# DLRM tower: fifteen fields looked up on chip for tiles 0 and 1, five for tiles 2 to 7

**Profiler page.** The page is one execution under the profiler, slowest core; times in us unless marked ns, Lnnn a source line. Parts: engine busy times, 40 slices in busy tenths (PEclk is TensorE's granted clock), DMA queues, the critical chain, the costliest instruction groups (busy, mean ns, idle before and its releaser), DMA issues.

```text
span 850.2 us, 13645 instructions
## 1 busy us (share of the span) xinstructions
PE 801.4 (94%) x4960; PEld 706.5 (83%) x4960; DVE 560.9 (66%) x946; ACT 533.9 (63%) x1033; POOL 523.3 (62%) x550
## 2 busy tenths in 40 slices
PE   4737798999999999999999999999999999999997
PEld 3526587889898989899898989899898989898887
DVE  4986685576766666676757666675767666666641
ACT  3765675575757576675757576665757575765640
POOL 6777777777777777777777777777576670000000
PEclk9976999999999999999999999999999999999999
DMA  6403112121121212121121212121211211010000
GB/s 158 140 7 84 53 23 69 23 69 24 23 56 26 65 23 70 23 69 23 29 58 25 58 23 70 23 69 24 67 22 25 55 25 60 16 62 17 17 1 1
DMA packets 64073, 37.66 MB, mean 44 GB/s; under 512 B 48681, under 2 KB 60235, under 8 KB 63958
## 3 DMA queue, kind: packets, MB, share of 16 engines
q1 hardware_dynamic: 46598, 32.30, 13.6%
q0 software_dynamic: 17408, 4.49, 6.7%
HBM read 21.00 MB, written 15.74 MB: 43 GB/s over the span
## 4 chain that ended last, share of the span: by engine, by line
PE 83%; POOL 12%; issue 4%; ACT 0%; DVE 0%; DMA 0%; POOLq 0%
PE mps L364 16%; POOL emb L269 11%; PE zps L323 10%; PE x1ps L335 10%; PE x1ps L336 10%; PE x1ps L337 9%; PE gps L355 4%; PE gps L357 4%; PE gps L356 4%; PE mps L384 3%; PE x1ps L342 3%; PE zps L314 3%; PE mps L373 2%; PE mps L374 2%; PE x1ps L332 2%
## 5 line engine op out<-in xcount | busy, mean ns | idle before, releaser
L269 POOL DMA_INDIRECT emb<-tbl_dram,ids_all x544 | 522.6, 961 | 179.2 <-issue 164.6
L454 ACT ACTIVATE zh<-zps 128x512 fp32r<-128x512 f32 x384 | 228.5, 595 | 145.1 <-PE zps L323 144.1
L601 DVE TENSOR_TENSOR zl<-zps,zh 128x512 fp32r<-128x512 f32 x384 | 263.2, 685 | 58.7 <-ACT zps L455 58.2
L455 ACT ACTIVATE zps<-zps 128x512 f32<-128x512 f32 x384 | 228.3, 595 | 0.0
L620 DVE COPY gt<-gps 128x320 f32<-128x320 f32 x256 | 124.9, 488 | 137.4 <-PE gps L357 136.4
L323 PE MATMUL zps<-x2t,sel 80*128 80x512 f32 x384 | 172.0, 449 | 2.2 <-DVE x2t L595 1.1
L364 PE MATMUL mps<-gt,w_sb 128*128 128x128 f32 x1248 | 161.2, 275 | 0.6 <-DVE gt L620 0.6
L364 PEld LDWEIGHTS mps<-gt,w_sb 128*128 128x128 f32 x1248 | 156.6, 191 | 4.8 <-DVE gt L620 0.8
L335 PE MATMUL x1ps<-zh,w0h 128*128 128x512 f32 x384 | 153.5, 400 | 0.0
L336 PE MATMUL x1ps<-zh,w0l 128*128 128x512 f32 x384 | 152.9, 398 | 0.0
L337 PE MATMUL x1ps<-zl,w0h 128*128 128x512 f32 x384 | 151.2, 394 | 0.0
(11 more groups left out here) (74 smaller groups left out, 760.2 us busy)
## 6 DMA issues: line engine op xcount, KB each, us to landing
xrows<-x SPq DMA_DIRECT2D x16, 960.0 KB
xdiag<-xrows SPq DMA_DIRECT2D x256, 40.0 KB
emb<-tbl_dram,ids_all POOLq DMA_INDIRECT x544
wt<-w_top_dram SPq DMA_DIRECT2D x2, 512.0 KB
gt<-w_first_dram SPq DMA_DIRECT2D x1, 384.0 KB, 5.1
gt<-dense_t_dram SPq DMA_DIRECT2D x3, 128.0 KB
gt<-w_second_dram SPq DMA_DIRECT2D x1, 320.0 KB
gt<-tbl_dram SPq DMA_DIRECT2D x5, 62.5 KB
```

The lines of the kernel that those rows point to most:

```text
L269: pool.indirect_dma_start(emb[u][:, f, :], None, tables[f], bass.IndirectOffsetOnAxis(ap=ids_all[:, t, f:f + 1], axis=0)).then_inc(emb_in[ ...
L454: act.activation(zh[:, s % ZRING, :], src, ACT.Square).then_inc(zh_made, 1)
L455: act.activation(src, src, ACT.Square).then_inc(zf_made, 1)
L601: dve.tensor_tensor(zl[:, s % ZRING, :], src, zh[:, s % ZRING, :], ALU.subtract).then_inc(zl_made, 1)
```

**Starting point.**

| | us |
|---|---|
| median of three runs | 853.16 |
| lowest, highest | 851.17, 853.92 |
| the profiled execution | 852.04 |
| its span | 850.2 |

**Reference program.**

```python
e = jnp.stack([tbl_f[ids[:, f]] for f in range(39)], axis=1)   # (2048, 39, 16)
def cin(X0, weights):              # W0: (39*39, 128), W1: (39*128, 128)
    Xi, res = X0, []
    for W in weights:
        z = jnp.einsum('bmd,bnd->bdmn', X0, Xi)
        z = z.reshape(B, D, 39 * Xi.shape[1])
        Xi = jnp.einsum('bdp,po->bod', z, W)
        res.append(Xi)
    return jnp.sum(jnp.concatenate(res, axis=1), axis=-1)
h = jnp.concatenate([cin(e, [W0, W1]), dense_ctx], axis=1)
h = jnp.maximum(h @ W_top1 + b_top1, 0.0)
h = jnp.maximum(h @ W_top2 + b_top2, 0.0)
y = h @ W_top3                     # (2048, 1)
```

**Change tried.** Tables with 1,250 rows (ten fields) are kept in SBUF too, ten rows to a partition. These ten fields are looked up for tiles 0 and 1 only; the five fields with 1,000 rows for tiles 0 to 7. GpSimd so gathers 24 fields for tiles 0 and 1, 34 for tiles 2 to 7 and 39 for tiles 8 to 15 (564 gathers in place of 544). There are 20 rounds again: five of 512 columns, ten of 320 columns ahead of the first step, and the last five (tiles 4 to 7) inside the first step, as is the split of the dense weights. The tables and one-hots lie where the second layer's weights `w1_sb` go, so these are loaded once the last lookup is done. Tiles 1 to 3 are laid out from fill 18, not 14. The clearing of `xdiag` goes ahead of ScalarE's one-hots. The diff, cut to its core:

```diff
...
-FIRST_TURN = STEP - 2 * TX
-LAY_OUT = FIRST_TURN - 2
-LOOKED = (8, 20, 25, 29, 31)
-ORDER = [f for f in range(FIELDS) if f not in LOOKED] + list(LOOKED)
-GATHERED = FIELDS - len(LOOKED)
-ROWS, LSH = 1000, 3
-LW = 1 << LSH
-LH = ROWS // LW
-LT = 4
+HURRIED = 4
+SLOTS = ALL + Y_AT + 1
+TENS = (2, 10, 13, 16, 19, 22, 26, 32, 35, 37)
+EIGHTS = (8, 20, 25, 29, 31)
+BIG = [f for f in range(FIELDS) if f not in TENS + EIGHTS]
+ORDER = BIG + list(TENS) + list(EIGHTS)
+TEN_AT, EIGHT_AT = len(BIG), len(BIG) + len(TENS)
+LH, TEN, EIGHT = 125, 10, 8
+TEN_TILES, EIGHT_TILES, LT = 2, 8, 4
 LCOLS = LT * P
-LOOKS = len(LOOKED) * TILES // LT
+FIRST_JOBS, PAIR_JOBS, LAST_JOBS = len(EIGHTS), len(TENS) // 2, len(EIGHTS)
+HEAD_JOBS = FIRST_JOBS + PAIR_JOBS
+JOBS = HEAD_JOBS + LAST_JOBS
+ROUNDS = FIRST_JOBS + 2 * PAIR_JOBS + LAST_JOBS
 OHS = 3
-SLOTS = ALL + Y_AT + 1
-def dlrm_tower(nc, ids, ids_looked, pick, lanes, dense_t, tables, select, select_t, w0_first, w0_second, w1, w_top1, b_top1, w_top2, b_top2, w_top3, y):
+HOT, LOOK, LANE = 3, 4, 6
+DENSE_AT = 14
...
+        def turn_fills(t):
+            return (20, 21, 22, 23) if t < HURRIED else (16, 18, 20, 22)
+        def lay_out_fill(t):
+            return 18 if t < HURRIED else 14
...
+        def fields_gathered(t):
+            return TEN_AT if t < TEN_TILES else EIGHT_AT if t < EIGHT_TILES else FIELDS
...
+        def job_rounds(n):
+            if n < FIRST_JOBS:
+                return n, n + 1
+            if n < HEAD_JOBS:
+                return 2 * n - FIRST_JOBS, 2 * n - FIRST_JOBS + 2
+            return n + PAIR_JOBS, n + PAIR_JOBS + 1
...
             sp.dma_start(ids_all[:, 0, :], ids[0:P, :]).then_inc(ids_in[0], 16)
-            sp.dma_start(ids_all[:, 1:TILES, :], ids[P:BATCH, :].rearrange("(t p) f -> p t f", p=P)).then_inc(ids_in[1], 16)
             sp.dma_start(high_ids, ids_looked).then_inc(high_in, 16)
             sp.dma_start(pick_sb, pick).then_inc(small_in, 16)
             sp.dma_start(lanes_sb[:], lanes).then_inc(small_in, 16)
-            for f in range(len(LOOKED)):
-                sp.dma_start(small[:, f, :], tables[GATHERED + f].rearrange("(h l) d -> h (l d)", l=LW)).then_inc(small_in, 16)
+            sp.dma_start(eights_sb, eights.rearrange("f (h l) d -> h f (l d)", l=EIGHT)).then_inc(small_in, 16)
+            sp.dma_start(ids_all[:, 1:TILES, :], ids[P:BATCH, :].rearrange("(t p) f -> p t f", p=P)).then_inc(ids_in[1], 16)
+            sp.dma_start(tens_sb, tens.rearrange("f (h l) d -> h f (l d)", l=TEN)).then_inc(small_in, 16)
...
-            sp.dma_start(w1_sb[:], w1.rearrange("(m n) o -> n m o", m=FIELDS)).then_inc(w1_in, 16)
...
+                if t == 1:
+                    sp.wait_ge(found, ROUNDS)
+                    sp.dma_start(w1_sb[:], w1.rearrange("(m n) o -> n m o", m=FIELDS)).then_inc(w1_in, 16)
...
-                for f in range(GATHERED):
+                for f in range(fields_gathered(t)):
...
+            def spread_rows(n):
+                wait(pe, hot_made, n - 1)
+                pe.matmul(job_bank(n)[:], pick_sb[:, n, :], high_rows, start=True, stop=True).then_inc(spread, 1)
+            def look_up(n):
+                pe.wait_ge(hot_made, n + 1)
+                for r in range(*job_rounds(n)):
+                    wait(pe, masked, r - 1)
+                    out = gps[r % 2]
+                    if FIRST_JOBS <= n < HEAD_JOBS:
+                        pair, u = n - FIRST_JOBS, r - job_rounds(n)[0]
+                        for a in range(2):
+                            last = pe.matmul(out[:, a * TEN * D:(a + 1) * TEN * D],
+                                             hot[0:LH, n % OHS, (2 * a + u) * P:(2 * a + u + 1) * P],
+                                             tens_sb[:, 2 * pair + a, :], start=True, stop=True)
+                    else:
+                        f = n if n < FIRST_JOBS else n - HEAD_JOBS
+                        for a in range(LT):
+                            last = pe.matmul(out[:, a * P:(a + 1) * P], hot[0:LH, n % OHS, a * P:(a + 1) * P],
+                                             eights_sb[:, f, :], start=True, stop=True)
+                    last.then_inc(found, 1)
             pe.wait_ge(high_made, 1)
-            pe.wait_ge(small_in, 16 * (2 + len(LOOKED)))
-            for k in range(LOOKS + 1):
-                if k < LOOKS:
-                    spread_rows(k)
-                if k >= 1:
-                    look_up(k - 1)
+            pe.wait_ge(small_in, 16 * 4)
+            for n in range(HEAD_JOBS + 1):
+                if n < HEAD_JOBS:
+                    spread_rows(n)
+                if n >= 1:
+                    look_up(n - 1)
...
+                    pe.wait_ge(w1_in, 16)
...
-            pe.wait_ge(dense_split, 2)
-            pe.wait_ge(w1_in, 16)
-            pe.wait_ge(top_in, 16 * 4)
...
+                if 0 <= s < LAST_JOBS:
+                    spread_rows(HEAD_JOBS + s)
+                if 0 <= s - LOOK < LAST_JOBS:
+                    look_up(HEAD_JOBS + s - LOOK)
...
+                if t < EIGHT_TILES:
+                    wait(act, xl_made, t - 1)
+                    act.wait_ge(looked_made, ROUNDS if t >= LT else ROUNDS - LAST_JOBS)
+                    act.copy(emb[u][:, EIGHT_AT:FIELDS, :], looked_eights[:, t, :, :]).then_inc(looked_put, 1)
+                if t < TEN_TILES:
+                    act.copy(emb[u][:, TEN_AT:EIGHT_AT, :], looked_tens[:, t, :, :]).then_inc(looked_put, 1)
+                if t < EIGHT_TILES:
+                    act.wait_ge(looked_put, puts(t))
+                act.wait_ge(emb_in[u], 16 * gathers(t))
...
-            act.wait_ge(small_in, 16 * (2 + len(LOOKED)))
-            for k in range(LOOKS):
-                one_hot(k)
...
             act.wait_ge(zeros_made, 1)
             for g in range(GROUPS):
                 act.copy(xdiag[:, g, :, :, :].rearrange("p e k m -> p e (k m)"),
                          zeros.unsqueeze(1).to_broadcast([P, GB, XK])).then_inc(diag_cleared, 1)
+            act.wait_ge(small_in, 16 * 4)
+            for n in range(HEAD_JOBS):
+                one_hot(n)
             act.wait_ge(ones_made, 3)
             lay_out(0)
             for s in range(SLOTS):
+                if 0 <= s - HOT < LAST_JOBS:
+                    one_hot(HEAD_JOBS + s - HOT)
...
+            dve.wait_ge(small_in, 16 * 4)
+            dve.tensor_scalar(high_ids, high_ids, lanes_sb[0:JOBS, 1 + EIGHT + TEN:2 + EIGHT + TEN], None, ALU.mult).then_inc(high_raised, 1)
+            dve.wait_ge(high_raised, 1)
+            dve.tensor_scalar(high_ids, high_ids, 16, None, ALU.logical_shift_right).then_inc(high_raised, 1)
+            dve.wait_ge(high_raised, 2)
             dve.tensor_copy(high_rows, high_ids).then_inc(high_made, 1)
...
+            def pick_lane(n):
+                for r in range(*job_rounds(n)):
+                    if FIRST_JOBS <= n < HEAD_JOBS:
+                        pair, u = n - FIRST_JOBS, r - job_rounds(n)[0]
+                        a, lanes_of, mask_of = 2, TEN, ten_mask[:, u, 2 * pair:2 * pair + 2, :]
+                        out = looked_tens[:, u, 2 * pair:2 * pair + 2, :]
+                    else:
+                        f, first = (n, 0) if n < FIRST_JOBS else (n - HEAD_JOBS, LT)
+                        a, lanes_of, mask_of = LT, EIGHT, eight_mask[:, first:first + LT, f, :]
+                        out = looked_eights[:, first:first + LT, f, :]
+                    cols = a * lanes_of * D
+                    kept = product[:, 0:cols].rearrange("b (a d l) -> b a d l", a=a, d=D)
+                    dve.wait_ge(found, r + 1)
+                    wait(dve, looked_made, r)
+                    dve.tensor_tensor(kept.rearrange("b a d l -> b a l d"),
+                                      gps[r % 2][:, 0:cols].rearrange("b (a l d) -> b a l d", a=a, l=lanes_of),
+                                      mask_of.unsqueeze(3).to_broadcast([P, a, lanes_of, D]), ALU.mult).then_inc(masked, 1)
+                    dve.wait_ge(masked, r + 1)
+                    dve.tensor_reduce(out, kept, mybir.AxisListType.X, ALU.add).then_inc(looked_made, 1)
+            for n in range(FIRST_JOBS):
+                pick_lane(n)
...
+            for n in range(FIRST_JOBS, HEAD_JOBS):
+                pick_lane(n)
...
+            def split_dense():
+                mid, low = (slice(k * RROWS, (k + 1) * RROWS) for k in (1, 2))
+                dve.wait_ge(dense_w_in, 16 * 6)
+                dve.wait_ge(dense_in, 16 * 3)
+                dve.tensor_copy(wt1c[:], wt1cf).then_inc(dense_high, 1)
+                dve.tensor_copy(dense[:], densef).then_inc(dense_high, 1)
+                dve.wait_ge(dense_high, 2)
+                dve.tensor_tensor(wt1c[low, :], wt1cf[low, :], wt1c[low, :], ALU.subtract).then_inc(dense_split, 1)
+                dve.tensor_tensor(dense[mid, :], densef[mid, :], dense[mid, :], ALU.subtract).then_inc(dense_split, 1)
...
+                if 0 <= s - LANE < LAST_JOBS:
```

(136 more changed lines are left out.)

9 lines of the change are left out of this document (removed).

**Outcome.** About level: a run takes 0.3% more time than it did.

The changed kernel takes 855.0 us (median of 8 runs, 853.31 to 855.63) against 852.35 us before: the ratio is 1.003, with a 95% interval of 1.0018 to 1.0042. It is slower by 0.3%. The profiled execution took 855.15 us with a span of 852.9 us (852.04 and 850.2 before).

The account below looks back on a forecast made before the run. The first 100 us or so were taken as bound by VectorE, then GpSimd's gathers, with TensorE full afterwards. Terms of -15 (front), -8 (waits) and +10 us (first-step work) summed to -13 us: 840 us, range 831 to 849.

Parts of the forecast that it names:

- Tile 0 some 15 us earlier: Front, before the first step: fewer and shorter lookup rounds and the moved weight split let tile 0 start some 15 us earlier.
- The estimate of 5 us for the longer loads and the second mask: Before the first lookup round: 800 KB of larger tables, the range of ids and a second mask add an estimated 5 us.
- The shorter rounds: Lookups ahead of tile 0: ten rounds of 320 columns, estimated at 1.3 us each, where rounds took 1.86 us.
- the 19.6 us reckoned: Path to tile 0: 15 us less from fewer and shorter rounds, and 4.6 us for the weight split moved away.
- No more waits for the gathers of tiles 1 and 2, 8 us: Splits of tiles 1 and 2: with 24 gathers, about 30 us a tile, they no longer wait, saving about 8 us.
- A charge of 10 us for the work in the first step: First step: five rounds on VectorE (9.3 us) and the weight split (4.6 us), with little slack, charged at 10 us.
- TensorE full from there, at one tile in about 47 us, and untouched by the change: After the early tiles' splits: TensorE is full at about 47 us a tile, and the change leaves that work alone.
- 564 gathers hidden: Tiles 8 to 15: 49 us of gathers against 47; all 564 end near 712 us, before the last split near 740.
- The strongest way to a slower end, the late load of the second layer's weights: Second step: late weight load and late row writes hold TensorE 20 us or more, about 860 us; slower overall 0.06.

**Why the prediction was wrong.**

**The main cause of the measured outcome: the work put into the first step cost as much as the change gained elsewhere.** Forecast were 840 us, from a sum of -15 (front), -8 (waits) and +10 us (work in the first step); measured were 855.0 us, where the kernel before took 852.35. The change brings tile 0 12.1 us forward (its first quarter begins at 62.13 us in place of 74.25) and takes away 7.9 us of TensorE's waits for the gathers of tiles 1 and 2, 20.0 us in all. But the first step takes 55.5 us in place of 41.3, although a wait of 5.4 us for gathers, which it held before, is gone: the work in it costs 19.6 us. That this work is the reason was shown by taking it out: with the five lookup jobs for tiles 4 to 7 and the split of the dense weights ahead of the step again, and the old order of layout and turning, so that what was left of the change was in the main the larger tables and the shifted gathers, the first step took 36.5 us, and the kernel 845.49 us, 0.9921 of the time before. Part of the work taken out again alone did not do it: with the lookup jobs back alone the kernel took 850.88 us, with the order of the turns back alone 852.2 us. The split of the dense weights was not taken out alone.

Point by point:

- **Tile 0 some 15 us earlier.** Right in kind, 12.1 us by VectorE's timeline. The estimate of 5 us for the longer loads and the second mask was too small: the first product of a lookup starts at 24.23 us in place of 14.91, 9.3 us later. VectorE waits 14.1 us for the ten tables, of 781 KB. The shorter rounds came as forecast (about 1.35 us from one to the next against 1.3), and from the first product to the split of tile 0 it took 21.4 us less, a little more than the 19.6 us reckoned. With all that was moved into the first step back in front, tile 0 began 1.95 us later than before the change (76.20 against 74.25): the gain in front was work moved, not work saved.
- **No more waits for the gathers of tiles 1 and 2, 8 us.** Right. TensorE's waits for the split of a tile fell from 17.2 us in three to 5.9 us in one; the waits for tiles 1 and 2, 5.4 and 2.5 us, are gone.
- **A charge of 10 us for the work in the first step.** This is the term that failed. Without the wait of 5.4 us the step before took 35.9 us, so the work cost 19.6 us (55.5 - 35.9). The charge was reckoned from VectorE's 9.3 us of lookup rounds and 4.6 us of split alone, with the fills taken as 1 us each. By quarters of tile 0 the step grew by 9.1, 4.3, 3.6 (its wait taken off) and 2.6 us.
  - The first two quarters, 13.4 us, are the lookup jobs: with these alone back in front, the two took 8.04 and 7.15 us in place of 16.83 and 11.47, about as short as before the change (7.73 and 7.15). The charge left out TensorE's clock. TensorE begins this step at 1.2 GHz; with the jobs in the step it stayed there for 14.2 us, with them in front for 4.8 us. The fills came 2.54 us apart in that time, where the kernel before had 1.71 us at the same clock and 0.93 us once the clock had risen. With TensorE kept busy ahead of the step, so that the clock stood at 2.4 GHz, the first quarter fell from 16.83 to 11.27 us and the kernel to 848.31 us. The charge also left out ScalarE, which takes 1.2 us for the one-hot of each job and was busy 9.83 of 10 us once the clock was up; that ScalarE then sets the pace is argued, not shown. In the second quarter VectorE was full, as the charge had it (11.37 of 11.47 us).
  - The third quarter holds the split of the dense weights, 4.65 us on VectorE as forecast; VectorE was busy 14.78 of 15.39 us.
  - The fourth quarter is the new order of the turns, for which the sum had no term: four turns in a row made TensorE wait for VectorE's copies. With the old order alone this quarter took 9.20 us in place of 11.80, as before the change, but the third grew to 18.46 us, since tile 1's split then came behind that of the dense weights. The new order also cost 2.2 us in the second and third step (47.6 and 48.4 us in place of 46.6 and 47.3).
- **TensorE full from there, at one tile in about 47 us, and untouched by the change.** Right from tile 3 to the last tile: tile 3 began 0.3 us earlier than before, and the start of the last quarter of tile 15 moved only from 814.88 to 814.64 us. So each microsecond lost or won in the first three steps stands in the end.
- **564 gathers hidden.** Right: the last was issued at 722 us, thirty before the last split at 752.9 us, and no split from tile 1 on waited for gathers, so the longer gathering of tiles 8 to 15 cost nothing.
- **The strongest way to a slower end, the late load of the second layer's weights.** Forecast as a hold of 20 us or more in the second step. It was not this: TensorE waited 0.6 us in all ahead of the second layer's products, as before, and the second step took 47.6 us in place of 51.1. The kernel is slower without it.
- **The last 3 us.** With the gain gone (0.24 us were left at the last quarter of tile 15) the profiled execution was longer in the tail, where the clock fell to 1.2 GHz and 78 products took 11.08 us in place of 8.97, 2.9 us in all, and by 0.4 us outside the span. Both profiles taken of the changed kernel had that fall, the one of the kernel before had not. Of the five profiles of other variants one had it (TensorE kept busy ahead of the first step, again 38.3 us from that quarter to the end); the other four took 35.4 to 35.5 us there. And with TensorE's waits in the tail filled the median stayed at 855.42 us, so whether the fall makes the median slower, or comes by chance with the execution, was not settled. The explanation of why there is no gain does not rest on it.

The Trainium skill, "TensorE: Matmul & The Clock Gate", Part 1 (What's actually happening), says that the array is throttled by default and that activity releases it. The trace agrees on the two levels, 0.50 and 1.00 of 2.4 GHz. In the kernel before the clock rose at 78.5 us, after four microseconds of fills without a break; in the changed kernel, with a lookup product between each two fills, it stayed at 1.2 GHz past 76.3 us, though TensorE was occupied from 62.1 us on. Its records there:

```profile
66.51 0.60 PE L328 MATMUL mps<-h,w_sb 15*128 15x512 bf16 x1
67.04 0.80 PE L378 MATMUL zps<-x2t,sel 80*128 80x512 f32 x1
67.64 0.63 PE L390 MATMUL x1ps<-zh,w0h 128*128 128x512 f32 x1
68.06 0.63 PE L391 MATMUL x1ps<-zh,w0l 128*128 128x512 f32 x1
68.49 0.63 PE L392 MATMUL x1ps<-zl,w0h 128*128 128x512 f32 x1
```

The first is a lookup's product, the other four are a fill, each at 0.6 us or more; at 2.4 GHz the last three take 0.40 us each. Why the clock rose later with the lookup's products between the fills stays open; that it did is shown by the run with the jobs back in front.

**What to carry to other kernels.**

Work moved out of a serial start into the first pipelined step is only hidden if that step has slack on every engine the work uses, and the first step is a poor place to look for it: its pipeline is just filling, and TensorE may still be at half its clock. Reckon such a move on all engines, from the rows of that very step and not of a steady one, and take parts of a bundled change out again before judging it: here the bundle was slower by 0.3%, and without the three parts that loaded the first step it was faster by 0.8%, and that gain lies in the two steps that no longer wait for gathers, not in the front.

**What the hardware showed that was not expected.**

- Writing the masked product so that the sum reads neighbouring numbers shifts the cost and does not remove it: the product of 512 columns went from 0.69 to 1.08 us, the sum from 1.02 to 0.69 us, and the round from 1.71 to 1.77 us of both.
- Twenty-six added products with unread results, most of them in 5.9 us in which TensorE otherwise sat idle, brought the changed kernel from 1.003 of the time before to 0.9962, some 5.8 us; the last quarter of tile 15 began 4.6 us earlier.
- Runs of one kernel spread with the clock: with the lookup jobs in front alone ten runs lay between 846.84 and 854.62 us, and the shortest of them had the highest mean granted clock (0.988, against 0.978 in the longest). The Trainium skill, "TensorE: Matmul & The Clock Gate", Part 1 (What's actually happening), says that how long the slow beginning lasts differs from run to run. The spread is in keeping with it, but it is not shown to be the cause: only one of the ten executions was profiled.
